# Packed expert numbers, register shifts and new orders of work in a two-layer mixture-of-experts kernel

## The edit

The experts of eight tiles are packed, three bits each, into one 32-bit word: VectorE multiplies the expert numbers by powers of 8 and sums them in groups of eight. Each engine loads the few words of a stage into registers once, and gets a tile's expert by a shift and a mask in registers instead of one read from SBUF per tile. The two routed shares of a token are both added by VectorE; for three of the four batches of the first layer GpSimd had summed them. In the second layer two small operations of the normalization go from GpSimd to VectorE or fall away. The orders of work on VectorE, ScalarE and TensorE change in the front, in the recurrence and at the end; additions of shared sums move behind the first routed tiles, the sum of the biases moves ahead of them, and one shared sum uses other banks. TensorE gets extra products in the front whose results nobody uses (`warm`), and other numbers of them in the recurrence (`keep_clock`). On GpSimd the filling of the padding rows moves behind the constants. ScalarE's orders in the front and the recurrence change in the same manner (not all of these lines are shown).

```diff
+PACK = 8
+WORDS = 4
+READ_AHEAD = 3
 RW = C + 2
...
-SH_DOWN_BANKS = ((2, 3, 5, 3), (7, 7, 3, 5))
+SH_DOWN_BANKS = ((3, 4, 5, 3), (7, 7, 3, 5))
...
-        tile_expert = sb("tile_expert", [P, STAGES * TABLE], I32)
+        tile_expert = sb("tile_expert", [P, PACK * WORDS])
+        tile_word = sb("tile_word", [P, STAGES * WORDS], I32)
+        power8 = sb("power8", [P, PACK * WORDS])
...
-        def column(i):
-            return stage(i) * TABLE + i - FIRST[stage(i)]
-        def read_expert(eng, regs, layer, i):
-            if i < G:
-                if i in FIRST:
-                    eng.wait_ge(experts_known, STAGES * layer + stage(i) + 1)
-                eng.load(regs[i:i + 1], tile_expert[0:1, column(i):column(i) + 1])
-        def read_first(eng, regs, layer):
-            eng.wait_ge(experts_known, STAGES * layer + 1)
-            eng.load(regs[0:REGS_AHEAD], tile_expert[0:1, 0:REGS_AHEAD])
+        def word(i):
+            s = stage(i)
+            return s * WORDS + (i - FIRST[s]) // PACK, 3 * ((i - FIRST[s]) % PACK)
+        def read_experts(eng, regs, layer, i):
+            if i in FIRST[0:STAGES]:
+                s = FIRST.index(i)
+                at = slice(s * WORDS, s * WORDS + -(-SIZE[s] // PACK))
+                eng.wait_ge(experts_known, STAGES * layer + s + 1)
+                eng.load(regs[at], tile_word[0:1, at])
+        def expert(eng, regs, i):
+            at, bit = word(i)
+            return eng.snap((eng.snap(regs[at], min_val=0, max_val=E ** PACK - 1) >> bit) & (E - 1))
...
+            sp.dma_start(b2_loaded_all[:, 0:E], bproj.rearrange("(a e) c -> a e c", a=1).broadcast_to([P, E, C])
+                         ).then_inc(b2_loaded, 16)
+            sp.dma_start(b2_loaded_all[:, E], bproj_s.rearrange("(a c) -> a c", a=1).broadcast_to([P, C])
+                         ).then_inc(b2_loaded, 16)
             sp.dma_start(w1raw[:, 0:E], wfc.rearrange("e c h -> c e h")).then_inc(w1_loaded, 16)
...
             def ln_rstd(layer, g):
                 at = slice(g * TG, (g + 1) * TG)
                 pool.wait_ge(var_ready, layer * NB + g + 1)
-                steps.link(pool.tensor_scalar(veps[:, at], moments[:, at, 1], EPS, X_SCALE ** -2.0, ALU.add, ALU.mult))
+                if layer == 0:
+                    steps.link(pool.tensor_scalar(veps[:, at], moments[:, at, 1], EPS, X_SCALE ** -2.0, ALU.add, ALU.mult))
                 ins = pool.tensor_tensor(rstd[:, at], veps[:, at], minus_half[:, 0], ALU.pow)
                 if g in ACT_NORMS[layer]:
                     steps.link(ins)
-                    steps.link(pool.tensor_tensor(shift[:, at], moments[:, at, 0], rstd[:, at], ALU.mult))
-                    ins = pool.tensor_scalar(shift[:, at], shift[:, at], -1.0, None, ALU.mult)
+                    if layer:
+                        ins = pool.tensor_tensor(shift[:, at], less_mean[:, at], rstd[:, at], ALU.mult)
+                    else:
+                        steps.link(pool.tensor_tensor(shift[:, at], moments[:, at, 0], rstd[:, at], ALU.mult))
+                        ins = pool.tensor_scalar(shift[:, at], shift[:, at], -1.0, None, ALU.mult)
                 ins.then_inc(rstd_ready, 1)
...
-            def sum_shares(g):
-                pool.wait_ge(routed_back[g], 16)
-                pool.tensor_tensor(routed[:, g * TG:(g + 1) * TG, 0], routed[:, g * TG:(g + 1) * TG, 0],
-                                   routed[:, g * TG:(g + 1) * TG, 1], ALU.add).then_inc(routed_summed, 1)
...
-            both_rstd(0)
-            sum_shares(1)
-            first_rstd(0)
-            sum_shares(2)
-            both_rstd(1)
-            first_rstd(1)
-            sum_shares(3)
-            both_rstd(2)
-            first_rstd(2)
+            for g in range(3):
+                both_rstd(g)
+                first_rstd(g)
...
-                read_first(act, regs, layer)
+                read_experts(act, regs, layer, 0)
                 act.load(un_reg, un[0:1, 1:2].bitcast(I32))
                 for i in range(G):
-                    gelu(layer, i, act.snap(regs[i], min_val=0, max_val=E - 1))
-                    read_expert(act, regs, layer, i + REGS_AHEAD)
+                    gelu(layer, i, expert(act, regs, i))
+                    read_experts(act, regs, layer, i + READ_AHEAD)
...
-                dve.tensor_scalar(tile_expert[:, at], rt[:, 0, 0:n], float(E - 1), None, ALU.min).then_inc(experts_known, 1)
+                link(dve.scalar_tensor_tensor(tile_expert[:, 0:n], rt[:, 0, 0:n], float(E - 1), power8[:, 0:n], ALU.min,
+                                              ALU.mult))
+                words = -(-n // PACK)
+                with nc.allow_low_precision(reason="whole numbers below 2 ** 24"):
+                    dve.tensor_reduce(tile_word[:, s * WORDS:s * WORDS + words],
+                                      tile_expert[:, 0:words * PACK].rearrange("p (w q) -> p w q", q=PACK), AX.X, ALU.add
+                                      ).then_inc(experts_known, 1)
             def take_tiles(s):
...
             def first_table(layer):
                 count_tiles(layer, 0)
                 find_rows(layer, 0)
-                take_tiles(0)
...
             def routed_tiles(layer):
-                read_first(dve, regs, layer)
+                read_experts(dve, regs, layer, 0)
                 split(layer, 0)
                 split(layer, 1)
                 for i in range(G + 3):
                     if i >= 3:
-                        evict(layer, i - 3, dve.snap(regs[i - 3], min_val=0, max_val=E - 1))
+                        evict(layer, i - 3, expert(dve, regs, i - 3))
                     if i + 2 < G:
                         split(layer, i + 2)
-                    read_expert(dve, regs, layer, i + REGS_AHEAD)
-                    if layer == 0 and i == 0:
-                        join_biases()
+                    read_experts(dve, regs, layer, i + READ_AHEAD - 3)
+                    if layer == 0 and i < 2:
+                        sh_add(0, i)
                     if i == 1:
+                        take_tiles(0)
+                    if i == 2:
                         count_tiles(layer, 1)
-                    if i == 2:
+                    if i == 3:
                         find_rows(layer, 1)
-                    if i == 4:
+                    if i == 5:
                         take_tiles(1)
-                    if i == 6:
+                    if i == 7:
                         count_tiles(layer, 2)
-                    if i == 8:
+                    if i == 9:
                         find_rows(layer, 2)
...
-                if layer == 0 and g:
-                    dve.wait_ge(routed_summed, g)
-                else:
-                    dve.wait_ge(routed_back[g], 16 * (layer + 1))
-                    link(dve.tensor_tensor(mine, mine, routed[:, g * TG:(g + 1) * TG, 1], ALU.add))
+                dve.wait_ge(routed_back[g], 16 * (layer + 1))
+                link(dve.tensor_tensor(mine, mine, routed[:, g * TG:(g + 1) * TG, 1], ALU.add))
                 return dve.tensor_tensor(mine, mine, routed[:, g * TG:(g + 1) * TG, 0], ALU.add)
...
             def state_stats(b):
+                at = slice(b * TG, (b + 1) * TG)
                 dve.wait_ge(h_added, b + 1)
-                add_stats(b).then_inc(var_ready, 1)
+                link(add_stats(b))
+                dve.tensor_scalar(less_mean[:, at], moments[:, at, 0], -1.0, None, ALU.mult)
+                dve.tensor_scalar(veps[:, at], moments[:, at, 1], EPS, X_SCALE ** -2.0, ALU.add, ALU.mult
+                                  ).then_inc(var_ready, 1)
...
             small_weights()
+            join_biases()
             split_shared()
             link(choose(0, 1))
             place(0, 1)
...
             scales(1)
             dve.memset(pick[:, 0, 0:1], 0.0).then_inc(scales_ready, 1)
             first_table(0)
-            sh_add(0, 0)
             for q in range(NB):
                 low_weights(q)
-            sh_add(0, 1)
             routed_tiles(0)
             sum_routed(0)
             sh_add(0, 2)
             norm_shift(0)
-            sh_add(0, 3)
             link(combine(0, 1))
             add_scales(0)
             sum_stats(1)
             link(combine(0, 2))
             norm_shift(1)
+            sum_stats(2)
+            add_scales(1)
             weigh_cand(0)
             scan(0)
-            add_scales(1)
-            sum_stats(2)
+            norm_shift(2)
+            add_scales(2)
+            sh_add(0, 3)
+            add_states(0)
+            state_stats(0)
             link(combine(0, 3))
-            add_states(0)
-            norm_shift(2)
-            state_stats(0)
-            add_scales(2)
             sum_stats(3)
             weigh_cand(1)
             scan(1)
...
             state_stats(1)
             weigh_cand(2)
             link(choose(1, 0))
+            place(1, 0)
             scan(2)
-            place(1, 0)
             add_states(2)
```

(114 more changed lines are left out.)

## The computation

```python
x = x + 0.5 * ffn(layernorm(x))
x = x + recurrence(layernorm(x))
x = x + 0.5 * ffn(layernorm(x))

def ffn(x):                       # x: 2048 x 128
    shared = gelu(x @ Wfc_s + bfc_s) @ Wproj_s + bproj_s      # hidden size 512
    topk_p, topk_i = top_k(softmax(x @ Wr), 2)                # 8 experts
    gate = topk_p / sum(topk_p), put at topk_i
    routed = sum over e of gate[:, e] * (gelu(x @ Wfc[e] + bfc[e]) @ Wproj[e] + bproj[e])
    return shared + routed

def recurrence(x):                # with a layernorm of its own (gamma, beta) first
    z = sigmoid(n @ Wg.T + bg);  c = n @ Wc.T + bc
    h[t] = (1 - z[t]) * h[t-1] + z[t] * c[t]                  # over the 512 tokens
    return h + x
```

## Baseline

| | before |
| --- | --- |
| median of 3 runs | 301.65 us (298.63 to 302.95) |
| profiled execution, its own time | 298.0 us |
| its span | 296.3 us |
| TensorE busy | 266.8 us (90%) |
| VectorE, ScalarE, GpSimd busy | 196.9, 165.8, 168.3 us |
| mean granted TensorE clock | 0.95 of full speed |
| share of the chain that ended last | TensorE 65%, VectorE 11%, GpSimd 9% |

### Its profile

One profiled execution on the slowest core, in us unless ns is written; L12 is line 12 of the kernel. 1 busy time (PEld: TensorE's weight loads), 2 busy tenths in 40 slices (PEclk: granted clock), 3 DMA queues, 4 the chain that ended last, 5 costly groups with the idle time before them and its releaser, 6 DMA issues.

```text
span 296.3 us, 8477 instructions
## 1 busy us (share of the span) xinstructions
PE 266.8 (90%) x2292; PEld 220.6 (74%) x2292; DVE 196.9 (66%) x748; ACT 165.8 (56%) x458; POOL 168.3 (57%) x211
## 2 busy tenths in 40 slices
PE   7698868999999999999689789879999999999990
PEld 7483658989989999958235447738999999999890
DVE  3876697887655555416896889847786566556326
ACT  1676464555555655652779887346555645555430
POOL 7767777766454444533755178777776544445600
PEclk9956995999999999999979799999999999999998
DMA  7799932354521011026001112243545511010165
GB/s 226 231 332 298 199 101 82 100 156 112 136 56 38 32 34 38 30 66 256 0 1 35 38 36 81 90 116 82 136 120 146 126 37 36 30 39 29 47 222 212
DMA packets 30580, 30.97 MB, mean 105 GB/s; under 512 B 5060, under 2 KB 23912, under 8 KB 30536
## 3 DMA queue, kind: packets, MB, share of 16 engines
q1 hardware_dynamic: 24928, 20.89, 25.1%
q0 software_dynamic: 4544, 9.38, 9.6%
q10 hardware_dynamic: 1064, 0.16, 0.3%
HBM read 15.90 MB, written 12.42 MB: 96 GB/s over the span
## 4 chain that ended last, share of the span: by engine, by line
PE 65%; DVE 11%; POOL 9%; issue 4%; ACT 4%; DMA 4%; DVEq 0%; SPq 0%; POOLq 0%; ACTq 0%
PE ps L1243 31%; PE ps L1128 8%; PE ps L1130 7%; PE ps L1129 7%; POOL sorted L479 5%; PE ps L1203 3%; PE ps L1222 3%; PE ps L1164 2%; ACT h_sh L564 1%; DVE w L805 1%; DMA w1raw<-routed 1%; DVE xs L934 1%; PE ps L1295 1%; POOL rstd L448 1%; PE ps L1152 1%
## 5 line engine op out<-in xcount | busy, mean ns | idle before, releaser
L590 ACT ACTIVATE h<-ps,b1T 128x128 f32<-128x128 f32 x312 | 89.3, 368 | 75.5 <-PE ps L1130 57.9
L487 POOL DMA_INDIRECT routed<-y,xg x78 | 75.0, 961 | 65.1 <-DVE y L953 59.3
L1243 PE MATMUL ps<-w,h 128*128 x624 | 101.0, 298 | 0.1
L1243 PEld LDWEIGHTS ps<-w,h 128*128 128x128 f32 x624 | 80.7, 191 | 9.4 <-issue 1.5
L479 POOL DMA_INDIRECT sorted<-rows,slot x64 | 63.0, 985 | 27.7 <-issue 18.7
L1130 PE MATMUL ps<-xgT,w 128*128 128x128 f16 x312 | 61.8, 225 | 0.0
L1128 PE MATMUL ps<-xgT,w 128*128 128x128 f16 x312 | 60.9, 225 | 0.0
L1129 PE MATMUL ps<-xgT,w 128*128 128x128 f16 x312 | 60.6, 223 | 0.0
L943 DVE CAST xgT<-ps 128x128 f16<-128x128 f32 x78 | 22.5, 289 | 28.9 <-PE ps L1130 15.9
L1203 PEld LDWEIGHTS ps<-w,h_sh 128*128 128x128 f32 x256 | 30.8, 192 | 7.4 <-ACT h_sh L564 3.2
L1203 PE MATMUL ps<-w,h_sh 128*128 128x128 f32 x256 | 32.3, 277 | 3.7 <-ACT h_sh L564 3.1
(11 more groups left out here) (158 smaller groups left out, 320.7 us busy)
## 6 DMA issues: line engine op xcount, KB each, us to landing
xg<-sorted SPq DMA_DIRECT2D x78, 65.0 KB
w1raw<-routed SPq DMA_DIRECT2D x8, 512.0 KB, 5.2
w1raw<-in_L_ffn_Wfc SPq DMA_DIRECT2D x1, 2048.0 KB, 9.2
rows<-rows SPq DMA_DIRECT2D x8, 256.0 KB, 3.9
routed<-y,xg POOLq DMA_INDIRECT x78
sorted<-pads SPq DMA_DIRECT2D x16, 65.0 KB
xs<-in_L_attn_x SPq DMA_DIRECT2D x4, 256.0 KB, 4.2
sorted<-rows,slot POOLq DMA_INDIRECT x64, 4.3
```

The lines of the kernel that those rows point to most:

```text
L487: pool.indirect_dma_start(out=routed_dram[layer][:, :], out_offset=bass.IndirectOffsetOnAxis(ap=xgt_i[:, i, C:C + 1], axis=0), in_=y[:, i ...
L590: ins = act.activation(h[:, i % H_BUFS, at], bank(i % UP_BANKS)[:, at], ACT.Gelu_apprx_tanh, scale=un_reg, bias=b1T[:, ds(e * J + j, 1)])
L1243: ins = pe.matmul(to, h[:, i % H_BUFS, j * P:(j + 1) * P], w2f[:, ds(e * HID + j * C, C)], start=(j == 0), stop=(j == J - 1))
```

## Timing with the edit

Run time went down by 4.2%.

The changed kernel takes 286.42 us (median of 4 runs, 285.88 to 287.41) against 300.14 us (297.21 to 302.95) for the kernel before: the medians lie 13.7 us apart. The ratio is 0.958, 95% interval 0.948 to 0.967; it leaves out slow runs, as one of the kernel before was (302.95 us), and by it the gain is 12.6 us. In a repeat beside some of the later experiments it took 287.89 us against 299.48 us: 0.962, interval 0.954 to 0.970. It is faster; the forecast was 282 us with 272 to 292.

The account below looks back on a forecast made before the run. The prediction took TensorE's instruction stream to bound the routed tiles, VectorE the front and GpSimd's scatters the stretch between layers. Terms of 14, 2, about 1, 2.5 and 0.61 us sum to about 20 us: 301.65 becomes 282 us, range 272 to 292.

Parts of the forecast that it names:

- one term, forecast at 14 us: Routed tiles of both layers: 66 register reads leaving TensorE's stream, about 0.21 us each, all on the path.
- What bounds the tiles: In the 39 routed tiles of each layer, TensorE's spacing is set by its instruction stream, not its arithmetic.
- The front: Ahead of the first routed tile VectorE is the path; 2 us from its order, about 1 us from extra warming products.
- VectorE's order: Front: two shared-part additions (0.69 and 0.60 us) and the counting after the first table move away; 2 us counted.
- The warming products: Front: extra products gain about 1 us, since the granted clock is half for stretches there.
- Between the layers: GpSimd's scatters bound the path, with reciprocal roots between; two operations fewer per batch and earlier first placement give 2.5 us.
- GpSimd's shorter chain of roots: Between the layers: for each batch the 0.23 us operation and a second like it leave GpSimd; part of 2.5 us.
- earlier first placement: Between the layers: the first placement comes earlier; counted with the operations leaving GpSimd as 2.5 us.
- The end: At the kernel's end one addition of 0.61 us leaves the path.
- the addition named: At the end: the addition of 0.61 us that was to leave the path.
- The strongest way to the other side: TensorE register arithmetic costs 0.3 us a tile like the read, plus VectorE collision; near 309 us; slower given 0.03.
- a collision of 8 us on VectorE: Reordered middle stretch collides on VectorE, which adds both shares, costing 8 us more than it saves.

## Looking back

### Why the prediction was right, and where it was not

The forecast was 282 us, within 272 to 292; measured were 286.4 us, and 287.9 us in a repeat. The direction and the main mechanism were right: the main cause of the gain is the register read of an expert number that left TensorE's stream of instructions in each routed tile; with it put back the kernel loses 4.1 us. The sum was about 20 us, and 13.7 us were gained by the medians (11.6 us in the repeat), chiefly because one term, forecast at 14 us, came to 4.9 us. The time still lies in the range because the range was wide enough for that miss.

1. **What bounds the tiles: right, and the main cause of the gain.** The prediction said that TensorE's spacing in the 78 routed tiles is set by its instruction stream, in which a register read of an expert number stood in each tile, and not by the products. With that read put back on TensorE alone the kernel took 291.98 us beside 287.89 us for the changed kernel, and the routed stretches grew by 5.2 to 5.5 us; with the reads put back on ScalarE and VectorE alone those stretches grew by 0.7 us. So those two had slack in the tiles, as forecast; that kernel took 289.49 us, 1.6 to 3.1 us more than the changed one, but the most of it lay outside the tiles, and whether it is theirs stays open. With fixed expert numbers on TensorE, and so no register arithmetic for addresses at all, the tiles stood 1.73 us apart instead of 1.93 to 1.96 us: the changed kernel is still bound by issue there.

2. **The size of that term: wrong.** It was put at 0.21 us for each of 66 tiles, 14 us. The two stretches gave 4.9 us. The first error is the price of the shift and mask that replace the read. The prediction said that they take issue time, but took 0.15 to 0.27 us a tile as the gain, most of the full difference of 0.27 us between a tile with the read and one without. The 0.1 us that it allowed for the transpose missing in the latter was right (0.11 us: 1.73 us with and 1.62 us without one, with fixed numbers). But shift and mask cost about 0.2 us: where no read and no transpose stands, tiles are 1.62 to 1.67 us apart with TensorE's reads put back and 1.78 to 1.98 us in the changed kernel. The read cost about 0.3 us (0.30 us is the median duration of one), so some 0.1 us is left: ordinary tiles went from 2.06 and 2.07 us (medians of the two layers) to 1.96 and 1.93 us. Over 72 distances that is about 8.6 us. The second error is what was not counted: four distances in each layer became long, 2.1 to 2.9 us, and took 3.9 us back in all. Two of them follow a read of one or three words at a stage's start. The other two follow VectorE's making of a stage's table, which delays the split that the next transpose waits for. With fixed numbers on TensorE the former vanished and the latter stayed.

   Two lines were misread on the way. The 1.24 us and the 0.95 us of the chain of waits before are each the whole second product of a tile, in eight records, not a pair of products. And the tile with 0.95 us has a read too: it starts at 54.11 us, just ahead of that product. A short product was thus no sign of a stream without a read.

3. **The front: the forecast size (2 us from VectorE's order, 1 us from the warming products), by half of its reasons.** The first second product came 3.0 to 3.6 us earlier. With VectorE's order undone it came 1.8 to 2.5 us later, so the work did leave the path. But it moved behind the first tiles and lengthened the first layer's routed stretch by 1.2 us, so by time the order is worth about 0.7 us, which is within the spread of the runs (288.59 us without it, 287.89 us with it). The warming products are worth nothing that shows: 287.99 us without them. VectorE's first read of expert numbers took 0.98 us of the chain before; in the changed kernel 0.34 us of issue stands ahead of the first split, and the first read of words in VectorE's records starts behind it, at 44.46 us. What else brings the rest of the front's gain was not isolated. In the repeat's trace VectorE is not the path there any more: the chain runs through GpSimd's scatters and the landing of their data (3.12 us from 36.24 us on).

4. **Between the layers: about the forecast size, mostly for another reason.** Forecast were 2.5 us from GpSimd's shorter chain of roots and from an earlier first placement. The stretch gained 1.9 to 2.9 us. GpSimd's chain of scatters did not get shorter (26.3 us, before 25.9 us): it lost two small operations a batch, and two scatters took 1.69 and 1.89 us instead of 0.96 us. The gain lies ahead of the first scatter, which comes 40.7 us behind the start of the first layer's last three second products, before 44.4 us. Most of it came from one VectorE addition, the shared sum of the last batch, which had made VectorE wait for TensorE's last shared products before it added the second batch's routed shares. With that addition alone put back these shares are added 17.1 us behind that start, as before, instead of 15.0 us, and the first scatter comes at 43.1 us; the stretch was 2.7 to 3.8 us longer than in runs with a like granted clock, and the kernel took 289.62 us, 1.7 to 3.2 us more. The other 1.4 us ahead of the first scatter were not isolated; the earlier placement that was forecast may have its part there.

5. **The end: the size was right.** 0.6 us forecast, 0.5 us found, and the addition named is no longer between the last routed shares; no run put it back alone.

The strongest way to the other side, register arithmetic as dear as the read and a collision of 8 us on VectorE, came about in part: shift and mask gave back about 0.2 us of the read's 0.3 us. The collision did not: the stretch between the layers became shorter.

The Trainium skill, "TensorE: Matmul & The Clock Gate", section "Wait — 56ns, not 53.3ns?", gives 55.6 ns from one product of 128 columns to the next at the full clock. The trace with fixed expert numbers agrees: twelve first products in 0.67 us. The 0.12 us steps of the changed kernel are about twice that; in its records a register operation stands between those products.

The Trainium skill, "DMA: Bandwidth & Descriptors", section "Latency and other measured facts", puts the floor of a `tensor_load`, which is what such a register read is called in the trace, at about 600 ns. At that price 66 reads would have been 40 us, as an estimate from the page. The trace of the kernel before shows 0.30 us for a read of one number on TensorE, half of that floor, and the measurement decides; VectorE's first read, of three numbers, took 0.98 us of the chain.

### What to carry to other kernels

When an engine shows no idle time and yet takes longer than its arithmetic, compare its densest stretch with an ordinary one, and price each operation in which the two differ, also those that the change itself puts in. A register read in a stream of small products can be replaced by packed words, but what unpacks them stands in the same stream: here the read cost about 0.3 us a tile, shift and mask about 0.2 us, so 0.1 us was gained. Work moved off the path ahead of a pipelined loop must be priced where it lands, since inside the loop it can hold up the engine that bounds it.

### What was not expected of the hardware

- Two of GpSimd's scatters took 1.69 and 1.89 us instead of 0.96 us, both while VectorE ran a scan of 1.22 us over 512 elements; in the repeat two took 1.69 and 1.34 us. Before, a scatter at 176.12 us took 1.12 us although a scan of 1.26 us began with it, so the scan alone does not explain it; the cause was not tried.
- TensorE's granted clock between the layers is not the same from run to run of one kernel: in the stretch from 160 to 170 us it was 1.00 in one trace of the changed kernel and 0.83 in the other, and that stretch between the layers took 1.1 us longer. Four runs with single parts undone showed 0.50 to 0.66 there, and the two with TensorE's reads put back 0.83. A difference of 1 to 2 us in such a stretch cannot be put down to an edit without a look at this column.
